# Transposing two key blocks before their value matmuls in the second attention layer

## The diff under test

The value matmuls of a block are no longer issued right behind the transposes two blocks later. They are kept in a list, and issued when the list holds two blocks or when the next item is not a transpose. Where two blocks' transposes stand next to each other in the list of a slot and both have value matmuls behind them, PE's order goes from T, V, T, V to T, T, V, V; else it stays. The items give 6 such pairs in each head group (one each in the slots of 4, 5, 6 and 7 key blocks, two in the slot of 8), 48 in the kernel. No other engine's order changes, and no wait is added or taken out.

```diff
-                for it in slot_items(known):
+                items = slot_items(known)
+                late = []
+                for x, it in enumerate(items):
...
                         last.then_inc(t_full, 1)
                         if kb >= 2:
-                            values1(g, i, kb - 2)
+                            late.append(kb - 2)
+                        if len(late) == 2 or items[x + 1][0] != "T":
+                            for b in late:
+                                values1(g, i, b)
+                            late = []
```

## The computation

```python
q = _rmsnorm((x @ Wq.T).reshape(b, s, H, HD).transpose(0, 2, 1, 3), q_norm_w)
k = _rmsnorm((x @ Wk.T).reshape(b, s, HKV, HD).transpose(0, 2, 1, 3), k_norm_w)
scores = jnp.einsum('bkgqd,bksd->bkgqs', qg, k) / math.sqrt(HD)
bias = jnp.where(rel > 0, NEG_INF, slopes[:, :, None, None] * rel)
attn = jax.nn.softmax(scores + bias[None], axis=-1)
out = jnp.einsum('bkgqs,bksd->bkgqd', attn, v)
return out.reshape(b, s, H * HD) @ Wo.T
```

## Where the time went without the edit

| | before |
|---|---|
| time, median of 3 runs | 1701.0 us (1699.59 to 1701.35) |
| span of the profiled execution | 1699.5 us |
| granted TensorE clock, mean over the span | 0.958 |
| PE busy | 1520.9 us (89%) |
| PE weight loads busy | 1216.0 us (72%) |
| DVE busy | 1081.0 us (64%) |
| ACT busy | 918.1 us (54%) |
| POOL busy | 784.8 us (46%) |

### Its profile

The page is one execution under the profiler, slowest core; times in us unless marked ns, Lnnn a source line. Parts: engine busy times, 40 slices in busy tenths (PEclk is TensorE's granted clock), DMA queues, the critical chain, the costliest instruction groups (busy, mean ns, idle before and its releaser), DMA issues. The chain is left out here.

```text
span 1699.5 us, 27381 instructions
## 1 busy us (share of the span) xinstructions
PE 1520.9 (89%) x7804; PEld 1216.0 (72%) x7804; DVE 1081.0 (64%) x1892; ACT 918.1 (54%) x2270; POOL 784.8 (46%) x1102
## 2 busy tenths in 40 slices
PE   4989989659998998999899899899989989989997
PEld 3755555347777877878787787787878778767775
DVE  5558778836666766766676676667666767751222
ACT  3147767236655665655666566566656656642221
POOL 5335545535444544544544454454454445423242
PEclk9979999779999999999999999999999999999998
DMA  4000000401101011010100101001010110122131
GB/s 153 1 1 1 0 1 1 136 22 32 46 14 58 26 31 58 1 57 5 54 32 25 58 26 31 30 29 51 7 58 26 31 39 18 34 96 81 54 124 37
DMA packets 27874, 67.20 MB, mean 40 GB/s; under 512 B 3105, under 2 KB 3233, under 8 KB 27730
## 3 DMA queue, kind: packets, MB, share of 16 engines
q1 hardware_dynamic: 27730, 65.79, 12.4%
HBM read 55.82 MB, written 9.96 MB: 39 GB/s over the span
## 5 line engine op out<-in xcount | busy, mean ns | idle before, releaser
L1085 DVE TENSOR_TENSOR R<-T,R 128x512 fp32r<-128x512 f32 x416 | 284.2, 689 | 98.7 <-ACT R L855 55.1
L569 POOL TENSOR_SCALAR PB<-PB,RI 128x1024 f32<-128x1024 f32 (+7 forms) x320 | 312.0, 975 | 55.6 <-POOL RI L568 46.2
L568 POOL TENSOR_TENSOR RI<-SM,C 128x1 f32<-128x1 f32 x320 | 174.8, 546 | 319.3 <-ACT PB L813 241.2
L1161 DVE CUSTOM_DVE_ANT_0 PB<-S,REL,SLC 128x128 f32<-128x128 f32 (+7 forms) x256 | 207.2, 812 | 100.8 <-PE S L1317 100.5
L813 ACT ACTIVATE PB<-PB,NM 128x128 f32<-128x128 f32 (+7 forms) x256 | 197.7, 772 | 115.7 <-DVE NM L1161 113.7
L855 ACT ACTIVATE R<-T 128x512 fp32r<-128x512 f32 x288 | 169.3, 594 | 135.1 <-PE T L1555 132.8
L1555 PE MATMUL T<-C,PB 128*128 128x128 f32 x1152 | 173.1, 275 | 30.5 <-DVE R L1085 13.3
L1315 PE MATMUL S<-R 128*128 128x512 f32 (+2 forms) x488 | 183.3, 376 | 9.6 <-DVE NM L1161 4.6
L1555 PEld LDWEIGHTS T<-C,PB 128*128 128x128 f32 x1152 | 134.1, 140 | 60.7 <-DVE R L1085 24.5
L1317 PE MATMUL S<-R 128*128 128x512 f32 (+2 forms) x488 | 174.6, 358 | 0.0
L1316 PE MATMUL S<-R 128*128 128x512 f32 (+2 forms) x488 | 173.8, 356 | 0.0
(11 more groups left out here) (159 smaller groups left out, 3641.6 us busy)
## 6 DMA issues: line engine op xcount, KB each, us to landing
RAW<-w SPq DMA_DIRECT2D x36, 384.0 KB, 3.6
PB<-dequantised SPq DMA_DIRECT2D x20, 512.0 KB, 3.7
RAW<-w SPq DMA_DIRECT2D x38, 256.0 KB, 2.6
DQ<-codes SPq DMA_DIRECT2D x16, 352.0 KB, 3.4
DQ<-absmax SPq DMA_DIRECT2D x16, 352.0 KB, 3.0
dequantised<-DQ SPq DMA_DIRECT2D x16, 352.0 KB, 2.3
PB<-x SPq DMA_DIRECT2D x16, 256.0 KB, 3.0
x_scratch<-PB SPq DMA_DIRECT2D x8, 256.0 KB, 3.2
```

The source lines that it names most:

```text
L568: ch.link(e.tensor_tensor(RI[:, k:k + 1], SM[:, k:k + 1], C[:, C_EXP + 5:C_EXP + 6], ALU.pow))
L569: e.tensor_scalar(PB[:, m % 2, a, 0:L], PB[:, m % 2, a, 0:L], RI[:, k:k + 1], scale, ALU.mult, ALU.mult).then_inc(probs_ready, 1)
L1085: e.tensor_tensor(r(o + 512, 512), bank[:, :], rf(o, 512), ALU.subtract).then_inc(t_free, 1)
L1161: e.tensor_tensor_reduce(out=PB[:, m % 2, a, 0:L], in0=bank[:, 0:L], in1=REL[:, TOK - L:TOK], scale=SLC[:, a:a + 1], scalar=3.0e38, op0=AL ...
```

## Measured

Run time went up by 0.57%.

| | before | after |
|---|---|---|
| time, median | 1701.1 us (1699.59 to 1701.35, 4 runs) | 1710.46 us (1707.97 to 1714.48, 4 runs) |
| ratio to before | 1 | 1.0057, 95% interval 1.0044 to 1.0069 |
| span of the profiled execution (its own time after: 1714.48 us) | 1699.5 us | 1712.7 us |
| granted TensorE clock, mean over the span | 0.958 | 0.957 |
| DVE / ACT / POOL busy, us | 1081.0 / 918.1 / 784.8 | 1081.5 / 918.1 / 784.4 |

A forecast was written before the change was run, and what follows sets the result against it. The prediction took PE, hardly ever idle in the second attention's slots, as the bound, delayed there by waits for a free PSUM bank. Some 8 us lost less 1 us saved gave 1708 us, range 1699 to 1714.

The forecast's parts named there:

- The first pair of the slot of 8: Slot of 8 key blocks: block 3's moved-up transposes wait for their PSUM bank, about 0.65 us net, 8 times, 5 us.
- The other 32 pairs: Pairs outside the two loss terms, in the slots of 8 and 6: taken as even, neither gain nor loss.
- The slot of 6: Second transposes start no earlier; values end up to 0.7 us later, about half hidden by DVE's lag: 3 us, 8 groups.
- Savings of 1 us: Where nothing stands, the first value matmul's longer start behind a transpose, 0.09 us, is saved: 1 us in all.
- the forecast sum of 7 us: Whole kernel: some 8 us lost less 1 us saved, 1708 us; slower by over 0.2% given chance 0.63.

## Afterwards

### Why the prediction held in its sum, and which terms were off

**The main cause.** The value matmuls of one block had covered the wait of the next transposes for their PSUM bank, and the change moved them behind that wait. In the slot of 8 key blocks the second transposes start 1.17 us after the first, as before (1.19 us), with 0.51 us of idle time and no work between them; each slot of 8 is 0.90 us longer (19.47 to 20.37), 6.3 us in the first seven head groups, at full clock in both. With the pairs in these slots alone they grew by the same 0.9 us. With one block's value matmuls put ahead of the two transposes, which still ran in a row, the first pair took no longer than before, and the slot got 0.54 us of its 0.90 back.

**The first pair of the slot of 8, forecast as 0.65 us in each.** Right in mechanism and nearly in size: from the slot's start to the next scores, 8.99 us became 9.67, 0.68 us.

**The other 32 pairs taken as even.** This step failed for the second pair of the slot of 8, which costs 0.2 us: the moved-up transposes meet the addition of the output projection, which ends at 1233.72, and take 1.00 us instead of 0.79. That is about 1.5 us in seven groups. It failed as well for the slot of 7 in the last head group, where no projections are left and the stop ahead of the second transposes grew from 1.16 to 1.86 us. Elsewhere the pairs in the slots of 5 and 7 were even, and those in the slots of 4 about 0.1 us better.

**The slot of 6, forecast as 3 us in all.** The second transposes started no earlier, as forecast, and their stop for the output projection's bank grew from 1.54 to 2.23 us. The forecast let DVE's lag hide about half of the 0.7 us by which the value matmuls end later. By the starts it hid 0.48 us at the transposes of the queries, which no longer stand for DVE, but 0.28 us of this was lost again at the key's transpose right behind, which now does. So less than half was hidden: at full clock a slot is 0.48 us longer (23.60 to 24.08), 3.4 us in seven groups, and the last group's slot of 6 lost nothing.

**Savings of 1 us.** The first value matmul behind transposes does start its successor later (0.31 against 0.23 us), and one such start per pair is gone. But a second transpose block in a row costs about 0.1 us more than a lone one, whose beginning overlaps the matmuls ahead of it (0.79 us for two, 0.35 for a lone one without a wait). In the slots of 5 and 7 the two cancel; over the slots of 4, 5 and 7 the trace shows 0.7 us saved against the 1 us forecast.

**What was not in the prediction: the clock.** At full clock the terms of the first seven head groups are 6.3 (slots of 8) + 3.4 (slots of 6) - 0.7 (slots of 4, 5 and 7) = 9.0 us, without the last group, and the medians differ by 9.4. That the forecast sum of 7 us came this near is partly luck, for it hides shifts of several us. With the pairs only outside the slots of 8 the kernel took 1702.19 us, 1.2 us more than before, although the slots of 6 should have added 3.4; with the pairs only in the slots of 8 it took 14.0 us more, where these slots account for about 7. In the first case stretches at 1.2 GHz were gone from the slots of 6; in the second the slots of 2 ran longer at 1.2 GHz, 103.22 us instead of 98.98 in 7 groups. Three extra matmuls in the slots of 8, with no new wait, added 9.2 us where their own work is 5.0. The lost cover is thus shown slot by slot at full clock; that it is what the medians differ by is not, as the clock's part can be several us either way. The changed kernel's own four runs, from 1708.0 us at a mean clock of 0.961 to 1714.5 at 0.957, show how far it moves. The slowest of them is the profiled one, and its last head group alone took 3.8 us more than before (57.53 to 61.36), at a clock of 0.94 instead of 1.00. Not all of the spread lies in the edited loop: the part ahead of this attention's first query projection, the same in every kernel here, took 345.0 to 348.9 us in the seven traces.

What decides where the stretches at 1.2 GHz fall was not settled. The rows show such stretches after PE's stops, and the run with three extra matmuls shows that a longer head group can move them.

### What to carry to other kernels

Before grouping work of one kind on an in-order engine, look at what each item between two waits covers: with two banks in turn, the matmuls between two transposes are the time in which the other engines free the next bank. Work out each moved wait by the time at which its releaser ends, not by the idle time shown so far; a wait that shows no idle time may be covered by exactly the work that is moved. And where the clock of TensorE changes within a loop, compare stretches at equal granted clock before the difference of two medians is put down to an edit: here edits of 5.0 and 10.9 us of work came out at 9.2 and 8.9 us.

### What the runs showed of the hardware that was not expected

At the end of the slot of 1 key block PE stands 2.09 and 1.36 us, and a stretch at 1.2 GHz follows. It did not have a fixed price: in the runs with extra matmuls the slot of 2 behind it took 13.75 us at a granted clock of 0.95, 14.59 at 0.89 and 15.25 at 0.85. Three extra matmuls, 0.6 us more in each slot of 8, brought the mean clock of the runs, 0.958 to 0.960 before, down to 0.952 to 0.956, and six cost the kernel no more than three (8.9 and 9.2 us). The Trainium skill (TensorE: Matmul & The Clock Gate, section "What's actually happening") says that the gate's look at activity runs free and does not start with the kernel, so that the same kernel counts a different number of slow matmuls from run to run. The trace with six extra matmuls fits that within one execution, with 13.75 to 15.11 us for the slot of 2 from head group to head group.
